# Pads on two queues awaited per expert, causal masks in the maximum, band masks as quarters

## The chip, the cores and the metric

The kernel runs on one core of a Trainium2 chip. The metric is device microseconds (us) of one execution; lower is better. Engines are named as in the profile: PE is TensorE's matmuls and PEld its weight loads, DVE is VectorE, ACT is ScalarE, POOL is GpSimd, SP is SyncE, and SPq is SP's queue of DMA issues.

## What is computed

The reference is a chain of six layers over 16 sequences of 256 tokens of 128 numbers, each with a residual: a half-weighted block (an attention without a mask, and one of eight experts per token behind it), a causal attention, the same block again, a layer of shared and routed experts (two of eight per token), an attention within windows, and the expert layer once more. Cut to what the change touches:

```python
# attention of layer 0 (16 heads): causal
scores = einsum('bhqd,bhkd->bhqk', q, k) * scale - slopes * rel
scores = where(pos[None, :] > pos[:, None], finfo.min, scores)
out = softmax(scores) @ v
# attention of layer 1 (64 keys around each query, same sequences): band
band = (j >= c) & (j < c + WIN)
scores = where(band, scores, -inf)
# experts: argmax (layer 0) or top 2 of a softmax (layer 1), then
y = relu(hn2 @ w1[e] + b1[e]) @ w2[e] + b2[e]
```

## The kernel before

The work runs in phases with a barrier of all engines between them: loading, attention 0 (16 items), experts 1, attention 2 (32 items: 16 causal, then 16 of the layer-0 block), experts 3, routing 4, experts 5, attention 6 (16 items with the band), experts 7 and a last sum.

**Attention phases.** An item is 256 tokens. The program is a software pipeline of bodies, each of eight rounds u = 0 to 7, one round for two of the 16 heads. In a round PE runs `first` (scores with queries on the partitions, into `first_ps`, which has one copy), DVE takes the row maxima of it (`first_maximum`), and PE runs `second` (the same scores turned, less the maximum that came back through the transposed `mT` and a DMA into `q`), ACT takes its exponential, and PE multiplies it with the values. The next `first` waits for the maximum of the one before it. Into fixed rounds the rest of the pipeline is laid: projections, transposes, layer norm, `combine` and `divide` on DVE, routing. POOL cuts q and k in three parts, SP sends these out and in again and carries `mT`.

The causal kind masks `first` in two ways. For the first query tile (128 queries by 128 keys) DVE's `tensor_tensor_reduce` adds `after` (a 128 x 128 mask) and takes the maximum, once for each of two heads (L1139). For the second query tile PE first writes the mask into the score bank by a matmul `after` with the identity (L1296), the scores are accumulated on it in two pieces of 128 keys (L1302), and a plain `reduce_max` of 512 columns takes the maxima (L1142). `second` opens with `quarters` (L1278): four 64 x 64 matmuls write the mask from `halves`.

The band kind opens both `first` and `second` with `masks` (L1284): two matmuls of 128 x 128 with 320 columns each, identity by mask. Its maximum is a `reduce_max` of 640 columns (L1144).

**Ends of phases.** Routing scatters token rows into `rows`, one region per expert (POOL, L702). At the end of attention 0, attention 2, routing 4 and attention 6, `Table.fill` on DVE (L760 to L781) copies the counts to `padrow` first, then works out the table of blocks in ten dependent steps. SP's `pad` waits for `padrow`, loads eight registers from it and issues eight DMAs that write a padding block behind each expert's rows (L791); `settle` waits until all eight have landed. Then comes the barrier, and SP begins the next phase: it reads a block's place from the table (L1709) and loads the block (`x_in`, L1710); PE's first transpose (L1766) waits for that. In experts 7 the first 32 blocks are the shared ones, loaded by L1706 without a table.

Of the kernel before, what the change touches and what calls it, by code (L numbers as in the profile page):

```python
# [25 lines left out]
U16 = mybir.dt.uint16  # L26
# [79 lines left out]
class Kind:  # L106


    def __init__(self, name):
# [12 lines left out]
        if self.causal:  # L122
            self.first_pieces[1:] = [(1, 0, P, P), (1, P, P, 2 * P)]
# [17 lines left out]
def allocate(nc, ctx, t):  # L141
# [19 lines left out]
    c.after = sb("after", [P, P], BF16)  # L161
    c.halves = sb("halves", [P, 2, P], BF16)
    c.mhalf = sb("mhalf", [P, 4], F32)
# [102 lines left out]
def load_behind(nc, c, t, sp, i):  # L266
# [461 lines left out]
class Table:  # L728
# [5 lines left out]
    def __init__(self, ph, c, layer):  # L734
# [11 lines left out]
        self.padded = ph.count("padded", 16 * E)  # L746
# [37 lines left out]
    def pad(self, nc, sp, t):  # L784

        sp.wait_ge(self.padrow_ready.sem, self.padrow_ready.after(0))
        _, rows = nc.values_load_multi_w_load_instructions(
            self.c.padrow[0:1, 0:EXPERTS], engines=[mybir.EngineType.SP], min_val=0, max_val=SPARE - P,
            skip_runtime_bounds_check_because="a region's last free slot lies before the spare blocks")
# [21 lines left out]
def attention_phase(nc, c, t, n, parts):  # L811
# [5 lines left out]
    with ExitStack() as ctx:  # L817
# [13 lines left out]
        masked = ph.sb("masked", [P, 2, P], BF16)  # L831
# [47 lines left out]
        def _(sp):  # L879
# [78 lines left out]
            blocks_of.pad(nc, sp, t)  # L958
            blocks_of.settle(sp)
# [36 lines left out]
        def _(act):  # L996
# [75 lines left out]
            for i in bodies:  # L1072
                for u in range(8):
# [27 lines left out]
                    if u == 6 and routed(i - 5):  # L1101
                        routed(i - 5).double(nc, act, (i - 5) % SEQS, (i - 5) % DEEP)

        @block.vector
        def _(dve):
# [22 lines left out]
            def first_maximum(g, u):  # L1128
# [140 lines left out]
        def _(pe):  # L1269
            reader = {}  # L1270

            def quarters():

                for low in range(2):
                    for h in range(2):
                        rows, to = slice(HALF * h, HALF * h + HALF), slice(HALF * low, HALF * low + HALF)
                        out = second_ps[to, h, :].rearrange("p (b q) -> p b q", b=2)[:, :, 0:P]
                        nc.tensor.matmul(out, c.idb[rows, rows], spread(c.halves[rows, low, :], 2, 1), start=True,  # L1278
                                         stop=False)
# [7 lines left out]
            def first(g, u):  # L1287
# [6 lines left out]
                if kind.causal:  # L1294
                    for h in range(2):
                        nc.tensor.matmul(first_ps[:, h, 2 * P:3 * P], c.idb[:, :], c.after[:, :], start=True, stop=False)  # L1296
                if kind.band:
                    masks(kind, first_ps, MASK_AT[kind.name][0])
                for qt, lo, count, at in kind.first_pieces:
                    for h in range(2):  # L1300
                        half = slice(HALF * h, HALF * h + kind.score_k1)
                        ins = nc.tensor.matmul(first_ps[:, h, at:at + count], c.q[half, r, u, qt * P:(qt + 1) * P],  # L1302
                                               c.k[half, r, u, lo:lo + count], start=kind.full, stop=kind.full or at + count == kind.first_width)
                ins.then_inc(first_done.sem, 1)

            def second(g, u):
# [161 lines left out]
def route_phase(nc, c, t, n):  # L1468

    with ExitStack() as ctx:  # L1470
# [14 lines left out]
        def _(sp):  # L1485
# [7 lines left out]
            blocks_of.pad(nc, sp, t)  # L1493
            blocks_of.settle(sp)
# [52 lines left out]
        def _(act):  # L1547
            for i in bodies:
# [7 lines left out]
                rt.gate_exp(nc, act, i - 1, (i - 1) % ROWS_DEEP)  # L1556

# [32 lines left out]
def moe_phase(nc, c, t, n, layer, shared):  # L1590
# [8 lines left out]
    with ExitStack() as ctx:  # L1599
# [17 lines left out]
        staged = [ph.count(f"staged{w}", 1) for w in range(ups)]  # L1617
        block = ph.block()
# [84 lines left out]
        def _(sp):  # L1703
            def load(b):
# [3 lines left out]
                else:  # L1708
                    at = sp.value_load(c.table[0:1, 0, b - shared:b - shared + 1], min_val=0, max_val=SLOTS - P)  # L1709
# [24 lines left out]
        def _(pe):  # L1734
# [3 lines left out]
            pe.wait_ge(c.biases, 16 * (3 * (1 + CHUNKS) + 4))  # L1738
# [111 lines left out]
def lay_out(inputs):  # L1850
# [28 lines left out]
    def down(w):  # L1879
# [19 lines left out]
        floor, pads, over_partitions((np.arange(TILES) * P).astype(f32), np.arange(72).astype(f32))], axis=1)  # L1899
# [11 lines left out]

    halves = np.stack([np.concatenate([causal.T[HALF * low:HALF * low + HALF]] * 2) for low in range(2)], axis=1)

# [23 lines left out]
    for n in range(3):  # L1937
# [9 lines left out]
        "pick": half(pick.reshape(P, FF)), "tri": half(q[:, None] < q[None, :]), "mask": half(mask), "after": half(causal), "halves": half(halves), "qpos": half(qpos), "kpos": half(kpos),  # L1947
# [16 lines left out]
```

## Time and profile before

| | us |
|---|---|
| median of three runs | 2149.62 |
| lowest and highest run | 2144.97, 2149.75 |
| the profiled execution | 2142.42 |
| its span, first to last instruction | 2140.6 |

Over the span PE is busy 1779.0 us (83%), DVE 1329.4 (62%), ACT 1063.3 (50%), POOL 814.7 (38%); the mean granted clock of PE is 0.931 of full speed. These shares are averages over phases with different limits. The phases are read one by one: by windows, by the order of the rows within a round, and, at the ends of phases, by what happens between the last PE work of one phase and the first of the next.

### The profile page before, as it was taken

To read this page: it belongs to the slowest core of one execution; us is meant where nothing else is said; L and a number is where in the kernel's file an instruction comes from. 1 tells how busy PE (TensorE), PEld (TensorE's weight loads), DVE (VectorE), ACT (ScalarE), POOL (GpSimd) and SP (SyncE) were. 2 spreads that over 40 slices of the span, in tenths; PEclk is the share of its full clock that TensorE was granted. 3 is DMA by queue.
4 is the path that set the end of the run, shared out by engine and by line. 5 is a ranking of instruction groups with operands and counts; after the bars stand their busy time and mean duration, and the time that the engine had idled before them with its cause. 6 is when DMAs were issued, how large, how long until landed. Compare 5 with 4: busy or idle time off the path is not lost. (4 is left out here: it accounts for less than half of the span.)

```text
span 2140.6 us, 53252 instructions
## 1 busy us (share of the span) xinstructions
PE 1779.0 (83%) x19256; PEld 1345.2 (63%) x19256; DVE 1329.4 (62%) x4271; ACT 1063.3 (50%) x1898; POOL 814.7 (38%) x1124
## 2 busy tenths in 40 slices
PE   2788875948999888887788979995899995999994
PEld 1354544934666545444787869993355553999994
DVE  4799963226777689885327944444588886234445
ACT  1577762414666677775335634441355553234441
POOL 4455522433232345542345733332245544003331
PEclk7899997968999999998899989997799997999997
DMA  6455521233444434330224311113344431101114
GB/s 142 105 134 130 127 61 45 64 87 98 122 107 112 103 92 111 110 105 13 60 56 125 97 53 49 49 49 93 95 120 125 126 95 48 34 21 50 50 49 137
DMA packets 215881, 184.69 MB, mean 86 GB/s; under 512 B 25393, under 2 KB 190513, under 8 KB 215610
## 3 DMA queue, kind: packets, MB, share of 16 engines
q1 hardware_dynamic: 193144, 148.56, 27.4%
q0 software_dynamic: 13184, 27.42, 4.0%
q10 hardware_dynamic: 9298, 5.31, 0.8%
q8 instruction: 160, 2.62, 0.5%
q14 instruction: 95, 0.78, 0.1%
HBM read 98.71 MB, written 84.62 MB: 86 GB/s over the span
## 5 line engine op out<-in xcount | busy, mean ns | idle before, releaser
L1003 ACT ACTIVATE prob<-ps 128x1024 f32<-128x1024 f32 (+2 forms) x512 | 454.5, 888 | 314.3 <-PE ps L1322 311.6
L1144 DVE TENSOR_REDUCE m<-ps 128x4 f32<-128x1024 f32 (+1 forms) x384 | 416.9, 1086 | 126.8 <-PE ps L1302 123.4
L1726 POOL DMA_INDIRECT outs<-y,x_in x220 | 210.8, 958 | 497.2 <-DVE y L1671 496.6
L1758 PE MATMUL ps<-xT,ws 128*128 128x128 f32 x2896 | 362.6, 277 | 0.8 <-ACT ws L1700 0.8
L1758 PEld LDWEIGHTS ps<-xT,ws 128*128 128x128 f32 x2896 | 350.8, 194 | 3.4 <-issue 1.1
L1653 DVE TENSOR_TENSOR hidT<-sg,ps 128x512 f32<-128x512 f32 x174 | 119.5, 687 | 290.5 <-ACT sg L1680 290.5
L1774 PE MATMUL ps<-w,hidT 128*128 (+1 forms) x2016 | 266.6, 275 | 1.2 <-DVE hidT L1653 1.2
L1340 PE MATMUL ps<-prob,v 128*32 128x256 f32 (+4 forms) x4608 | 248.1, 335 | 0.4
L1774 PEld LDWEIGHTS ps<-w,hidT 128*128 128x128 f32 x2016 | 245.0, 192 | 1.7 <-issue 1.6
L1302 PE MATMUL ps<-k,q 48*128 48x256 bf16 (+2 forms) x2304 | 191.8, 256 | 58.8 <-DVE m L1144 48.7
L1680 ACT ACTIVATE sg<-ps 128x512 f32<-128x512 f32 x174 | 103.9, 597 | 273.6 <-PE ps L1758 273.6
L1322 PE MATMUL ps<-q,k 55*128 55x256 bf16 (+2 forms) x2304 | 185.6, 248 | 27.6 <-DMA q<-mT 19.0
L1302 PEld LDWEIGHTS ps<-k,q 48*128 48x128 bf16 (+1 forms) x2304 | 67.8, 96 | 188.0 <-DVE m L1144 95.6
L1340 PEld LDWEIGHTS ps<-prob,v 128*32 128x32 f32 x4608 | 124.1, 110 | 62.9 <-issue 22.6
L1322 PEld LDWEIGHTS ps<-q,k 55*128 55x128 bf16 x2304 | 82.1, 95 | 103.7 <-issue 36.1
L1284 PE MATMUL ps<-mask,idb 128*128 128x320 bf16 x512 | 118.3, 314 | 27.5 <-DVE m L1144 21.1
L1671 DVE COPY y<-ps 128x128 f32<-128x128 f32 x220 | 62.9, 286 | 118.2 <-PE ps L1778 115.9
L1660 DVE COPY ws<-w 128x512 f32 x220 | 91.9, 419 | 36.1 <-issue 25.7
L1766 PE MATMUL ps<-idf,x_in 128*128 128x128 f32 x252 | 70.7, 280 | 51.9 <-DMA x_in<-rows 51.9
L1139 DVE CUSTOM_DVE_ANT_0 masked<-ps,after 128x128 bf16<-128x128 f32 x256 | 63.8, 287 | 76.3 <-PE ps L1302 76.3
L702 POOL DMA_INDIRECT rows<-rows_6a,s_idx_6a x64 | 63.9, 999 | 93.5 <-DVE gates L682 78.8
L1685 ACT ACTIVATE hidT<-ps 128x512 f32<-128x512 f32 x78 | 46.6, 597 | 96.9 <-PE ps L1758 94.5
(300 smaller groups left out, 3123.2 us busy)
## 6 DMA issues: line engine op xcount, KB each, us to landing
parts<-part SPq DMA_DIRECT2D x128, 192.0 KB
q<-parts SPq DMA_DIRECT2D x128, 192.0 KB, 3.5
k<-parts SPq DMA_DIRECT2D x128, 192.0 KB, 4.4
parts<-part SPq DMA_DIRECT2D x128, 128.0 KB
x_in<-rows SPq DMA_DIRECT2D x220, 66.0 KB, 1.9
parts<-part SPq DMA_DIRECT2D x128, 64.0 KB
w<-in_w SPq DMA_DIRECT2D x16, 384.0 KB, 3.6
w<-in_w SPq DMA_DIRECT2D x16, 256.0 KB, 5.2
```

Source lines behind the costliest of these rows:

```text
L1003: nc.scalar.activation(prob[:, unit % 4, :, 0:width], second_ps[:, :, 0:width], ACT.Exp, scale=SCALE).then_inc(exp_done.sem, 1)
L1144: ins = nc.vector.reduce_max(m[:, :, :, u], first_ps[:, :, 0:kind.first_width].rearrange("p h (t k) -> p t h k", t=2), AX)
L1284: nc.tensor.matmul(ps[:, h, 0:kind.width], c.idb[:, :], c.mask[:, at:at + kind.width], start=True, stop=False)
L1302: ins = nc.tensor.matmul(first_ps[:, h, at:at + count], c.q[half, r, u, qt * P:(qt + 1) * P], c.k[half, r, u, lo:lo + count], start=kind.f ...
L1322: ins = nc.tensor.matmul(second_ps[:, h, at:at + count], c.k[half, r, u, kt * P:(kt + 1) * P], c.q[half, r, u, lo:lo + count], start=kind. ...
L1340: ins = nc.tensor.matmul(pv_ps[32 * h:32 * h + 32, to:to + count], c.v[:, g % VDEEP, kt, 4 * j + h, :], prob[:, (2 * j + h // 2) % 4, h % ...
L1653: nc.vector.tensor_tensor(hidT[:, (i + 1) % 2, :], sg[:, (i + 1) % 2, :], up_ps[(i + 1) % 2][1], ALU.mult).then_inc(hid_done.sem, 1)
L1660: nc.vector.tensor_copy(ws[:, b % 3, w, :], up_weights(expert, w, b)).then_inc(staged[w].sem, 1)
L1680: ins = nc.scalar.activation(sg[:, (i + 1) % 2, :], up_ps[(i + 1) % 2][0], ACT.Silu)
L1726: nc.gpsimd.indirect_dma_start(out=c.outs[:, :], out_offset=bass.IndirectOffsetOnAxis(ap=x_in[:, i % TURN, D:D + 1].bitcast(I32), axis=0), ...
L1758: ins = nc.tensor.matmul(up[w][:, f * P:(f + 1) * P], weights[:, f * P:(f + 1) * P], xT[:, (i + 1) % 4, :], start=bool(layer), stop=bool(l ...
L1774: ins = nc.tensor.matmul(y_ps[i % 2], hidT[:, i % 2, f * P:(f + 1) * P], c.w[:, bass.ds(e * stride + (ups * FF + f * D), D)], start=f == 0 ...
```

## The change

Three edits. (1) `pad` is run twice: SP issues the blocks of the even experts and ACT those of the odd ones, each after its own wait for `padrow` and its own register loads. `settle` is gone; each expert has a semaphore, and SP waits for the one of expert b ahead of the load of routed block b, for b below 8. The first threshold of the block count is -1 in place of 0, so that every expert has at least one block. (2) For causal items the `after` matmuls are gone, the second query tile's scores are written in one piece of 256 keys, and all four maxima are `tensor_tensor_reduce` with a mask `steps` (128 columns for the first tile, 256 for the second). (3) For the band, `second` opens with four quarter matmuls of 320 columns from `sides`. The new `steps` replaces `after` in one load in body 5 of attention 0, and `sides` is one load more there.

```diff
-            self.first_pieces[1:] = [(1, 0, P, P), (1, P, P, 2 * P)]
+            self.first_pieces[1:] = [(1, 0, 2 * P, P)]
...
-        sp.dma_start(c.after[:, :].bitcast(U16), t["after"]).then_inc(c.biases, 16)
+        sp.dma_start(c.steps[:, :].bitcast(U16), t["steps"]).then_inc(c.biases, 16)
         sp.dma_start(c.halves[:, :, :].bitcast(U16), t["halves"]).then_inc(c.biases, 16)
+        sp.dma_start(c.sides[:, :, :].bitcast(U16), t["sides"]).then_inc(c.biases, 16)
...
-        for e in range(EXPERTS):
-            sp.dma_start(self.c.rows[bass.ds(rows[e], P), :], t["pads"][e * P:(e + 1) * P, :]).then_inc(
-                self.padded.sem, 16)
-
-    def settle(self, sp):
-
-        sp.wait_ge(self.padded.sem, self.padded.after(0))
+        for e in experts:
+            eng.dma_start(self.c.rows[bass.ds(rows[e], P), :], t["pads"][e * P:(e + 1) * P, :]).then_inc(
+                self.c.padded[e], 16)
...
-            blocks_of.pad(nc, sp, t)
-            blocks_of.settle(sp)
+            blocks_of.pad(nc, sp, mybir.EngineType.SP, t, range(0, EXPERTS, 2))
...
+            blocks_of.pad(nc, act, mybir.EngineType.Activation, t, range(1, EXPERTS, 2))
...
-                        at = kind.first_at[qt]
-                        if kind.causal and qt == 0:
-                            for h in range(2):
-                                nc.vector.tensor_tensor_reduce(masked[:, h, :], first_ps[:, h, 0:P], c.after[:, :], 1.0,
-                                                               -BIG, ALU.add, ALU.max, m[:, 0, h, u:u + 1])
-                        else:
-                            ins = nc.vector.reduce_max(m[:, qt, :, u], first_ps[:, :, at:at + kind.keys[qt][1]], AX)
+                        at, count = kind.first_at[qt], kind.keys[qt][1]
+                        for h in range(2):
+                            ins = nc.vector.tensor_tensor_reduce(
+                                masked[:, h, at:at + count], first_ps[:, h, at:at + count], c.steps[:, P * (1 - qt):2 * P],
+                                1.0, -BIG, ALU.add, ALU.max, m[:, qt, h, u:u + 1])
...
+                        if kind.causal:
+                            out = second_ps[to, h, :].rearrange("p (b q) -> p b q", b=2)[:, :, 0:P]
+                            opening = spread(c.halves[rows, low, :], 2, 1)
+                        else:
+                            out, opening = second_ps[to, h, 0:kind.width], c.sides[rows, low, :]
+                        nc.tensor.matmul(out, c.idb[rows, rows], opening, start=True, stop=False)
...
-                if kind.causal:
-                    for h in range(2):
-                        nc.tensor.matmul(first_ps[:, h, 2 * P:3 * P], c.idb[:, :], c.after[:, :], start=True, stop=False)
...
-                if kind.causal:
-                    quarters()
-                if kind.band:
-                    masks(kind, second_ps, MASK_AT[kind.name][1])
+                if not kind.full:
+                    quarters(kind)
...
+                    if b - shared < E:
+
+                        sp.wait_ge(c.padded[b - shared], 16)
                     at = sp.value_load(c.table[0:1, 0, b - shared:b - shared + 1], min_val=0, max_val=SLOTS - P)
...
-        floor, pads, over_partitions((np.arange(TILES) * P).astype(f32), np.arange(72).astype(f32))], axis=1)
+        floor, pads, over_partitions(np.concatenate([[-1], np.arange(1, TILES) * P]).astype(f32), np.arange(72).astype(f32))], axis=1)
...
+    steps = np.concatenate([np.zeros((P, P)), causal], axis=1)
+    sides = np.stack([np.concatenate([seen[HALF * low:HALF * low + HALF]] * 2) for low in range(2)], axis=1)
```

PE, a causal round with the projections behind it, before: mask, first scores (k, q), quarters, second scores (q, k), projections.

```order
L1296 MATMUL ps<-after,idb 128x128 x2
L1302 MATMUL ps<-k,q 128x128 x6
L1278 MATMUL ps<-halves,idb 64x2x128 x4
L1322 MATMUL ps<-q,k 128x128 x6
L1392 MATMUL ps<-nT,wqkv 128x256 x2
L1402 MATMUL ps<-wqkv,nT 128x128 x2
```

The same round on PE after:

```order
L1298 MATMUL ps<-k,q 128x128 x2
L1298 MATMUL ps<-k,q 128x256 x2
L1278 MATMUL ps<-halves,idb 64x2x128 x4
L1316 MATMUL ps<-q,k 128x128 x6
L1386 MATMUL ps<-nT,wqkv 128x256 x2
L1396 MATMUL ps<-wqkv,nT 128x128 x2
```

Two matmuls of 128 columns are gone, and the four pieces of the second tile are two of twice the width; nothing else moved.

SP, from the last pad of attention 0 to the first block of experts 1, before (the names behind waits are semaphores):

```order
L791 ISA
L791 DMA rows<-in_pads 16x1056
L817 UNCONDITIONAL_BRANCH [waits padded_0]
L1702 UNCONDITIONAL_BRANCH [waits barrier_Pool_Activation_PE_DVE_SP_release]
L1709 TENSOR_LOAD table [waits prefilled]
L1709 ISA x2
L1710 ISA
L1710 DMA x_in<-rows 128x132
```

The same place on SP after:

```order
L793 ISA
L793 DMA rows<-in_pads 16x1056
L815 UNCONDITIONAL_BRANCH
L1697 UNCONDITIONAL_BRANCH [waits barrier_Pool_Activation_PE_DVE_SP_release]
L1707 TENSOR_LOAD table [waits padded0_0,prefilled]
L1707 ISA x2
L1708 ISA
L1708 DMA x_in<-rows 128x132
L1707 TENSOR_LOAD table [waits padded1_0]
```

The wait for the landed pads went from ahead of the barrier to behind it, one expert at a time. ACT has now, at its own end of the phase, behind its last transposes:

```order
L1015 ACTIVATE onT<-ps,col 128x256 [waits onT_done_0]
L569 ACTIVATE hT_0a<-ps,col 128x256 [waits hT_done_0a] x2
L789 TENSOR_LOAD padrow [waits padrow_ready_0]
L793 ISA
L793 DMA rows<-in_pads 16x1056
```

The register load and four such issues, which SP alone had before, stand on ACT's queue too.

## Rows read from the trace of the kernel before

**Rows 1.** Windows: from:to, length, busy us of each engine, clock, DMA, GB/s.

```profile
500.00:750.00 250.00, 235.85 (x3658) 148.95 (x3659) 183.49 (x753) 156.59 (x259) 75.81 (x105) 0.99 0.44 109
800.00:950.00 150.00, 124.93 (x1511) 74.86 (x1506) 136.04 (x326) 110.44 (x165) 83.69 (x143) 1.00 0.39 106
```

**Rows 2.** Timeline, end of attention 0: start, length, engine, line, operation, idle before.

```profile
340.39 5.62 SPq L791 DMA_DIRECT2D rows<-in_pads  x8
340.71 0.96 POOL L702 DMA_INDIRECT rows<-rows_0a,s_idx_0a  x1 [0.30 <-issue]
...
343.46 0.17 DVE L781 COPY run<-bc 128x8 f32<-128x8 f32 x1
349.01 2.59 SPq L1710 DMA_DIRECT2D x_in<-rows  x3
...
350.96 0.45 PE L1766 MATMUL ps<-idf,x_in 128*128 128x128 f32 x1 [12.64 <-DMA x_in<-rows]
```

**Rows 3.** One line, L791, same end: issue ns min/median/max, and landing.

```profile
L791 SPq DMA_DIRECT2D rows<-in_pads x8: 517/517/652, 340.4 to 345.5; - x8
...
DMA to landing us min/median/max: 2.1/2.2/2.4
```

**Rows 4.** Timeline at the ends of routing 4 and attention 6; L702's landing.

```profile
1247.01 0.96 POOL L702 DMA_INDIRECT rows<-rows,s_idx  x1 [0.30 <-issue]
...
1253.10 1.50 SPq L1710 DMA_DIRECT2D x_in<-rows  x2
...
1811.10 5.62 SPq L791 DMA_DIRECT2D rows<-in_pads  x8
...
1814.77 0.95 POOL L702 DMA_INDIRECT rows<-rows_6a,s_idx_6a  x1 [0.30 <-issue]
...
1818.86 1.32 SPq L1706 DMA_DIRECT2D x_in<-rows  x3
...
DMA to landing us min/median/max: 2.3/2.6/3.2
```

**Rows 5.** Timeline of one causal round (u = 3), PE's loads and DVE.

```profile
601.75 0.12 PEld L1296 LDWEIGHTS ps<-after,idb 128*128 128x128 bf16 x2 [0.20 <-DVE m L1142]
...
601.97 0.17 PEld L1302 LDWEIGHTS ps<-k,q 54*128 54x128 bf16 x6
...
602.24 0.11 PEld L1278 LDWEIGHTS ps<-halves,idb 64*64 64x64 bf16 x4
...
602.36 0.29 DVE L1139 CUSTOM_DVE_ANT_0 masked<-ps,after 128x128 bf16<-128x128 f32 x1 [0.34 <-PE ps L1302]
602.48 0.17 PEld L1322 LDWEIGHTS ps<-q,k 55*128 55x128 bf16 x6
...
602.57 0.28 DVE L1139 CUSTOM_DVE_ANT_0 masked<-ps,after 128x128 bf16<-128x128 f32 x1
...
602.78 0.69 DVE L1142 TENSOR_REDUCE m<-ps 128x2 f32<-128x512 f32 x1
```

**Rows 6.** Timeline, starts of later rounds: u = 4, u = 0, next u = 3.

```profile
604.05 0.21 PEld L1296 LDWEIGHTS ps<-after,idb 128*128 128x128 bf16 x2
...
611.67 0.13 PEld L1296 LDWEIGHTS ps<-after,idb 128*128 128x128 bf16 x2 [0.64 <-issue]
...
617.16 0.12 PEld L1296 LDWEIGHTS ps<-after,idb 128*128 128x128 bf16 x2 [0.20 <-DVE m L1142]
```

**Rows 7.** Lines by form, band phase, DVE: busy us, mean ns, idle before.

```profile
L1144 DVE TENSOR_REDUCE m<-ps 128x4 f32<-128x640 f32 x112 | 91.9, 821 | 43.2 <-PE ps L1302 41.3 <-issue 0.5
```

**Rows 8.** Waits, 500 to 735: us in total, times, longest.

```profile
PEld ps L1278 <- DMA q<-mT: 3.0, 3, 2.0
```

**Rows 9.** Timeline of the band: masks of `second`, its scores, a later `first`.

```profile
1643.60 0.12 PEld L1284 LDWEIGHTS ps<-mask,idb 128*128 128x128 bf16 x2
...
1643.98 0.11 PEld L1322 LDWEIGHTS ps<-q,k 55*128 55x128 bf16 x4 [0.26 <-issue]
...
1646.23 0.11 PEld L1284 LDWEIGHTS ps<-mask,idb 128*128 128x128 bf16 x2 [0.90 <-DVE m L1144]
```

More of the change, by code:

```diff
@@ L160, in allocate @@
     c.mask = sb("mask", [P, MASKS], BF16)
-    c.after = sb("after", [P, P], BF16)
+    c.steps = sb("steps", [P, 2 * P], BF16)
     c.halves = sb("halves", [P, 2, P], BF16)
+    c.sides = sb("sides", [P, 2, 320], BF16)
     c.mhalf = sb("mhalf", [P, 4], F32)
@@ L745, in __init__ @@
         self.padrow_ready = ph.count("padrow_ready", 1)
-        self.padded = ph.count("padded", 16 * E)
+        c.padded = [ph.nc.alloc_semaphore(f"padded{e}_{ph.n}") for e in range(E)]
     def fill(self, nc, dve):
@@ L782, in fill, with pad @@
         table.end()
-    def pad(self, nc, sp, t):
-        sp.wait_ge(self.padrow_ready.sem, self.padrow_ready.after(0))
+    def pad(self, nc, eng, engine, t, experts):
+        eng.wait_ge(self.padrow_ready.sem, self.padrow_ready.after(0))
         _, rows = nc.values_load_multi_w_load_instructions(
-            self.c.padrow[0:1, 0:EXPERTS], engines=[mybir.EngineType.SP], min_val=0, max_val=SPARE - P,
+            self.c.padrow[0:1, 0:EXPERTS], engines=[engine], min_val=0, max_val=SPARE - P,
             skip_runtime_bounds_check_because="a region's last free slot lies before the spare blocks")
-        for e in range(EXPERTS):
-            sp.dma_start(self.c.rows[bass.ds(rows[e], P), :], t["pads"][e * P:(e + 1) * P, :]).then_inc(
-                self.padded.sem, 16)
-    def settle(self, sp):
-        sp.wait_ge(self.padded.sem, self.padded.after(0))
+        for e in experts:
+            eng.dma_start(self.c.rows[bass.ds(rows[e], P), :], t["pads"][e * P:(e + 1) * P, :]).then_inc(
+                self.c.padded[e], 16)
 class Run:
@@ L830, in attention_phase @@
         prob = ph.sb("prob", [P, 4, 2, 512])
-        masked = ph.sb("masked", [P, 2, P], BF16)
+        masked = ph.sb("masked", [P, 2, 3 * P], BF16)
         oT = ph.sb("oT", [P, GROUPS, SEQ])
@@ L1270, in _, with quarters @@
             reader = {}
-            def quarters():
+            def quarters(kind):
                 for low in range(2):
@@ L1276, in quarters @@
                         rows, to = slice(HALF * h, HALF * h + HALF), slice(HALF * low, HALF * low + HALF)
-                        out = second_ps[to, h, :].rearrange("p (b q) -> p b q", b=2)[:, :, 0:P]
-                        nc.tensor.matmul(out, c.idb[rows, rows], spread(c.halves[rows, low, :], 2, 1), start=True,
-                                         stop=False)
+                        if kind.causal:
[4 more added lines that the diff above has]
+                        nc.tensor.matmul(out, c.idb[rows, rows], opening, start=True, stop=False)
             def masks(kind, ps, at):
@@ L1302, in first @@
                         ins = nc.tensor.matmul(first_ps[:, h, at:at + count], c.q[half, r, u, qt * P:(qt + 1) * P],
-                                               c.k[half, r, u, lo:lo + count], start=kind.full, stop=kind.full or at + count == kind.first_width)
+                                               c.k[half, r, u, lo:lo + count], start=not kind.band, stop=not kind.band or at + count == kind.first_width)
                 ins.then_inc(first_done.sem, 1)
@@ L1492, in _ @@
                     sp.dma_start(c.w[:, piece], t["w1"][:, piece]).then_inc(c.weights, 16)
-            blocks_of.pad(nc, sp, t)
-            blocks_of.settle(sp)
+            blocks_of.pad(nc, sp, mybir.EngineType.SP, t, range(0, EXPERTS, 2))
         @block.gpsimd
@@ L1556, in _ @@
                 rt.gate_exp(nc, act, i - 1, (i - 1) % ROWS_DEEP)
+            blocks_of.pad(nc, act, mybir.EngineType.Activation, t, range(1, EXPERTS, 2))
         @block.tensor
@@ L1617, in moe_phase @@
         staged = [ph.count(f"staged{w}", 1) for w in range(ups)]
+        ph.sems.extend(c.padded)
         block = ph.block()
@@ L1737, in _ @@
             pe.wait_ge(c.weights, 16 * (SEQS + layer * SEQS))
-            pe.wait_ge(c.biases, 16 * (3 * (1 + CHUNKS) + 4))
+            pe.wait_ge(c.biases, 16 * (3 * (1 + CHUNKS) + 5))
             pe.wait_ge(c.shared_weights, 16)
@@ L1910, in lay_out @@
                            band(0, 0, 160, P).T, band(96, P, 160, P).T], axis=1)
+    steps = np.concatenate([np.zeros((P, P)), causal], axis=1)
     halves = np.stack([np.concatenate([causal.T[HALF * low:HALF * low + HALF]] * 2) for low in range(2)], axis=1)
+    seen = mask[:, 2 * P + 320:]
+    sides = np.stack([np.concatenate([seen[HALF * low:HALF * low + HALF]] * 2) for low in range(2)], axis=1)
     def thirds(x):
@@ L1946, in lay_out @@
         "b0": biases, "idf": ident, "idb": half(ident),
-        "pick": half(pick.reshape(P, FF)), "tri": half(q[:, None] < q[None, :]), "mask": half(mask), "after": half(causal), "halves": half(halves), "qpos": half(qpos), "kpos": half(kpos),
+        "pick": half(pick.reshape(P, FF)), "tri": half(q[:, None] < q[None, :]), "mask": half(mask), "steps": half(steps), "halves": half(halves), "sides": half(sides), "qpos": half(qpos), "kpos": half(kpos),
     }
```

## The prediction, on record before the kernel ran

> **What bounds the kernel now.** I read the windows first. In the causal half of attention 2 PE is busy 235.85 of 250 us at a clock of 0.99; in the unmasked half 124.93 of 150 [rows 1]. So PE is near its limit in the masked stages, but the share alone does not say that every microsecond taken from PE is won. For that I read single rounds in order of time.
>
> In a causal round [rows 5] PE's `first` starts at 601.75, DVE's maxima start at 602.36, 0.61 later, and take until 603.47 (602.78 + 0.69). Meanwhile PE has `second` and whatever else the round holds. If that is short, PE waits for DVE ("0.20 <-DVE m L1142" in front of a `first` [rows 5, 6]); if it is long, DVE waits for PE. So the stage changes hands from round to round, and each edit is worth what it takes from the side that is late in that round.
>
> The third reading is the ends of phases. At the end of attention 0 DVE is done with the table at 343.63 (343.46 + 0.17), yet the first block is fetched only at 349.01 and PE stands idle for 12.64 us [rows 2]. What ends last there are the pads: eight issues from 340.4 to 345.5, that is 0.73 apart, and 2.2 us to landing [rows 3], so the last lands at 347.7. The first `x_in` follows 1.3 later, through the barrier and the table read.
>
> **Edit 1, pads.** It removes the wait for the landing from the barrier's path and halves the issue chain on SP. Next late at the end of attention 0 are DVE (343.63) and the second scatter of POOL, issued at 340.71 [rows 2]; such scatters land 2.6 us after issue [rows 4], so at 343.3. With the same 1.3 behind the barrier the first `x_in` goes at 344.9 instead of 349.0: 4.1 us. SP's fourth pad is now issued at 340.4 + 3 x 0.73 = 342.6 and landed by 344.8. The first load waits only for expert 0, landed at 342.6; the loads follow 0.86 apart (2.59 for three [rows 2]), so the seventh, which needs SP's last pad, would go at 350: the waits cost nothing. Behind them on SP stand only later loads of the same loop. On ACT nothing is queued behind the pads but the barrier, and ACT has been without work for long there; its loads of eight registers and four issues are not shown by any row. If ACT is as quick as SP, it is through by 343.1 (342.6 + 0.5) and hidden by DVE; if it starts 1 us later than SP, it would reach the barrier at 344.1 and cost 0.5 at each end. Attention 2 ends in the same pattern, and I count 4.1 again.
>
> At the end of routing 4 the load was at 1253.10, so the pads had landed at about 1251.8. But POOL's last scatter is issued only at 1247.01 and lands at 1249.6 [rows 4], later than anything else: the gain is 2.2. At the end of attention 6 the pads land at 1811.10 + 5.62 - 0.52 + 2.2 = 1818.4, and the last scatter at 1814.77 + 2.6 = 1817.4 [rows 3, 4]: 1.0. Sum 4.1 + 4.1 + 2.2 + 1.0 = **11.4**; between 8 (ACT late by 1 us, scatters landing after 3.2) and 13 (clear of both).
>
> **Edit 2, causal.** PE loses the two `after` matmuls, 0.22 us a round (601.75 to 601.97 [rows 5]); merging pieces leaves the number of columns as it was. On DVE one `reduce_max` of 512 columns becomes two `tensor_tensor_reduce` of 256. The trace has that operation only at 128 columns: 0.29 us, the next starting 0.21 behind it [rows 5]. A plain reduction costs 0.69 at 512 columns and 0.82 at 640 [rows 5, 7], 1.02 ns a column; this line gives 0.30 at 128, just what the custom operation takes. So I take 0.42 for 256 columns, with the next start 0.34 behind. DVE's part of a round is then 0.21 + 0.21 + 0.34 + 0.42 = 1.18 in place of 0.21 + 0.21 + 0.69 = 1.11: 0.07 more. Bounds: nothing more than before, if the operation's slope were flatter, and 0.39 more, if the four calls ran end to end (2 x 0.29 + 2 x 0.42 + 0.08, 1.50).
>
> Now round by round, in a body of 15.41 us (601.75 to 617.16 [rows 5, 6]). Round 3 holds the projections and is PE's own: -0.22. Rounds 4 to 7 (604.05 to 611.67) are two chains on DVE, maximum, `combine` or `divide`, maximum, with one `first` of PE in each: -0.22 + 2 x 0.07 = -0.08 each. Rounds 0 and 1 go through PE and ACT: -0.22 together. Round 2 is the bare loop PE, DVE, PE: -0.22 + 0.07 = -0.15. Together -0.75 a body. The last bodies of the causal half are already held by POOL's layer norm for the items that follow, so I count 13 of 16: -9.8. I take 1.3 off for the chain through SP: PE waits three times, 3.0 us in all, for the `mT` transfer [rows 8], and a faster body makes that wait longer at such places. **-8.5**. Bounds: -28 if all 128 rounds were PE's own (0.22 each), +10 from the rival below.
>
> **Edit 3, band.** The mask pair ahead of `second` takes 0.38 (1643.60 to 1643.98 [rows 9]). Quarters of 256 columns take 0.24 (602.24 to 602.48 [rows 5]); at 320 columns that is 0.30 in proportion, or 0.28 if a part of it is fixed. I take 0.09 saved a round. DVE is busy without a gap from round 3 to round 0 and PE waits for it there (0.90 at 1646.23 [rows 9]); only about three rounds of eight, those with projections and transposes, are PE's own. 16 bodies x 3 x 0.09 = **-4.3**, between 0 and -18 (128 x 0.14).
>
> **The loads.** `sides` adds one DMA issue on SP in body 5, where the unmasked bodies hang on SP's chain: one issue, 0.52 [rows 3], **+0.5**.
>
> **Sum.** -11.4 - 8.5 - 4.3 + 0.5 = -23.7. On the profiled execution's 2142.4 this gives 2118.7. That execution lies 7.2 us under the median of 2149.6, so the median after should be near **2126**.
>
> **Rivals.**
> (a) DVE takes the bound of the causal half. If each call with an accumulator holds the next until it has ended, a round on DVE is 0.39 longer, the five links with a maximum (two in each chain, one in the bare loop) turn -0.75 into -1.17 + 5 x 0.39 = +0.8 a body, +10 in 13 bodies, and the sum is -11.4 + 10 - 4.3 + 0.5 = -5, **2144**. Against it: the second call starts 0.21 behind a first that lasts 0.29, and the reduction again 0.21 behind [rows 5]. The Trainium skill, page "VectorE: DVE Perf Modes", section "The DRAIN you can't avoid", says that the next operation does not start until the pipe is empty, and in the same section that one that isn't held starts earlier; the rows here show the second kind, at 128 columns. By the first rule the time would be that of this rival. Chance 12%.
> (b) Edit 1 does not do what it says: ACT gets to its pads late, or the barrier still waits for something as late as the pads. If a third of the 11.4 is left, the sum is -16 and the time **2133**. For it: no row shows ACT issuing there. Against it: ACT has no work left. Chance 12%.
> (c) More rounds are PE's own than I counted, as 235.85 busy of 250 [rows 1] suggests. With -15 for the causal half and -10 for the band the sum is -36: **2114**. Against it stand the waits for DVE in rows 5, 6 and 9. Chance 10%.
> (d) Slower: the granted clock falls in the causal half because PE has less to do. A body's 14.5 us of PE work (15.41 x 235.85/250) becomes 12.8, 87% of 14.7; at half the clock it would be 25.5, some 11 us more a body. A little over two of 16 bodies at the lower level (1.2 instead of 2.4 GHz) would eat the whole gain, four would give **2170**. Against it: the unmasked half runs at 1.00 with 83% busy [rows 1]. Chance 3%.
>
> **How the numbers follow.** Forecast 63%, with 2118 to 2135 as its own range: it takes in a causal half held more by the `mT` chain (-4.5 there instead of -8.5: 2130) and the spread of runs of about 5 us. The range of 8 in 10 takes in (b) and most of (c): 2110 to 2141. Outside stay (a), (d) and the tail of (c). A measurement of this kernel can tell about 0.3%, 6.4 us, from no change, so faster means below 2143.2 and slower above 2156.1. Faster: all of the forecast, (b) and (c), and half of (a), 0.91; same: the other half of (a) with a little of (b)'s tail, 0.06; slower 0.03.
>
> **What would show it.** At the ends of phases: first `x_in` about 1.3 behind DVE's last step, PE's idle time ahead of L1766's successor near 8.5 instead of 12.64; pads of ACT beginning within 1 us of SP's. In the causal half: no matmul with `after`, four calls on DVE at 0.29, 0.29, 0.42, 0.42, starts 0.21, 0.21 and 0.34 apart, a body of 14.7. If the starts are 0.29 and 0.42 apart, (a) holds. In the band: 0.29 between the first quarter and the scores of `second`, and a body shorter by about 0.27. The forecast is wrong if the body of the causal half stays above 15, if the clock falls below 0.95 there, or if the barrier follows the pads as before.

## The result

The changed kernel takes 2120.28 us in the median (2119.17 to 2129.07), the kernel before in the same series 2147.30 (2143.64 to 2149.75): a ratio of 0.9885, 95% interval 0.9853 to 0.9916, so 18 to 32 us faster. The forecast was 2126 with 2110 to 2141. The two profiled executions differ by 22.6 us in span (2140.6 and 2118.0), where the sum of the prediction was 23.7. The total came out as forecast; two of its terms did not, in opposite directions. Of the runs below, one of the kernel with the band's edit alone (2255.18 us at a mean granted clock of 0.81) is left out of its median.

Stage by stage, in us, from one profiled execution of each. An end of phase runs from DVE's copy of `padrow` to the first `x_in`. Attention 2 is counted from its first cast of maxima on DVE (`mb`) and split at the cast of the last causal item; its first body thus stands in the row of experts 1.

| stretch | before | after | difference | forecast |
|---|---|---|---|---|
| attention 0, with loading | 339.2 | 340.5 | +1.3 | +0.5 |
| four ends of phases | 9.8, 9.7, 9.7, 8.9 | 5.9, 6.1, 7.7, 7.6 | -10.9 | -11.4 |
| experts 1 | 137.1 | 136.3 | -0.8 | 0 |
| attention 2, causal half | 234.2 | 232.3 | -2.0 | -8.5 |
| attention 2, unmasked half | 298.2 | 294.5 | -3.7 | 0 |
| experts 3, routing 4, experts 7, last sum | 537.0 | 537.4 | +0.3 | 0 |
| experts 5 and attention 6 | 556.8 | 549.8 | -7.0 | -4.3 |

**End of attention 0, after.** The timeline there, against [rows 2]:

```profile
341.65 2.73 ACTq L793 DMA_DIRECT2D rows<-in_pads  x4
341.74 2.91 SPq L793 DMA_DIRECT2D rows<-in_pads  x4
342.05 0.95 POOL L704 DMA_INDIRECT rows<-rows_0a,s_idx_0a  x1 [0.30 <-issue]
...
344.82 0.16 DVE L783 COPY run<-bc 128x8 f32<-128x8 f32 x1
346.41 2.64 SPq L1708 DMA_DIRECT2D x_in<-rows  x3
...
348.35 0.45 PE L1764 MATMUL ps<-idf,x_in 128*128 128x128 f32 x1 [8.69 <-DMA x_in<-rows]
```

ACT begins 0.09 ahead of SP; both have made their issues before DVE's last two steps, and the first block follows 1.5 behind the last write of the table (344.90). PE's idle time is 8.69 in place of 12.64. The pads themselves land later than before, which no longer matters here (the row of line 793, against [rows 3]):

```profile
DMA to landing us min/median/max: 2.5/2.8/3.1
```

**A causal round, after.** The same round as in [rows 5], PE's weight loads and DVE:

```profile
613.02 0.11 PEld L1298 LDWEIGHTS ps<-k,q 54*128 54x128 bf16 x4 [0.27 <-DVE m L1136]
613.29 0.11 PEld L1278 LDWEIGHTS ps<-halves,idb 64*64 64x64 bf16 x4 [0.16 <-issue]
613.40 0.29 DVE L1136 CUSTOM_DVE_ANT_0 masked<-ps,steps 128x128 bf16<-128x128 f32 x1
613.52 0.17 PEld L1316 LDWEIGHTS ps<-q,k 55*128 55x128 bf16 x6
613.62 0.29 DVE L1136 CUSTOM_DVE_ANT_0 masked<-ps,steps 128x128 bf16<-128x128 f32 x1
...
613.83 0.42 DVE L1136 CUSTOM_DVE_ANT_0 masked<-ps,steps 128x256 bf16<-128x256 f32 x1
...
614.17 0.42 DVE L1136 CUSTOM_DVE_ANT_0 masked<-ps,steps 128x256 bf16<-128x256 f32 x1
```

From the first load to the first call on DVE it is 0.38 where it was 0.61. The calls take 0.29, 0.29, 0.42, 0.42 and start 0.22, 0.21 and 0.34 apart, as forecast.

**The causal bodies.** DVE casts the maxima once a body (`mb`), so twelve casts span eleven bodies. Before and after, with the starts of the first and last cast:

```profile
L1125 DVE CAST mb<-m x12: 180/181/368, 519.1 to 688.7; 128x32 bf16<-128x32 f32 x12
```

```profile
L1123 DVE CAST mb<-m x12: 181/181/457, 516.3 to 682.7; 128x32 bf16<-128x32 f32 x12
```

169.6 and 166.4 us: 15.42 a body before, 15.13 after. Seven of the eleven after take 14.93 or less; single ones take 16.07, 15.46 and 15.39. The longest of them, in SP's, ACT's and PE's rows:

```profile
561.36 4.77 SPq L901 DMA_DIRECT2D parts<-part  x6
...
562.44 0.37 ACT L1025 ACTIVATE mT<-ps 16x256 bf16<-16x256 bf16 x1 [1.05 <-PE ps L1350]
...
566.17 0.52 SPq L938 DMA_DIRECT2D q<-mT  x1
...
567.98 0.11 PEld L1278 LDWEIGHTS ps<-halves,idb 64*64 64x64 bf16 x4 [1.31 <-DMA q<-mT]
```

The transposed maxima are ready at 562.81, but SP sends them only at 566.17, behind six issues of `parts`, and PE stands 1.31 us. One of the six took 2.22 us where most take 0.48:

```profile
L901 SPq DMA_DIRECT2D parts<-part x72: 359/483/2224, 499.9 to 670.5; - x72
```

Such a held issue comes up in the four longest of the eleven bodies: `mT` is sent 3.36, 2.79, 2.67 and 2.44 us after it is ready, and these bodies take 16.07, 15.46, 15.39 and 15.11. In the others it is sent 1.6 to 1.8 after, and none is over 14.93. So a delay of up to some 2.2 us costs a body nothing, and what exceeds that lengthens it. Before the change, delays of 2.43 and 2.34 stand among the eleven bodies too, and those bodies take no more than the rest, 15.42. The delays are not new; the shorter body has less room for them. In the waits from 495 to 730 the line of PE's wait for `mT` has grown from the 3.0 us in three waits of [rows 8] to:

```profile
PEld ps L1278 <- DMA q<-mT: 6.9, 7, 1.9
```

**The band, after.** The opening of `second` and its scores, against [rows 9]:

```profile
1642.15 0.11 PEld L1278 LDWEIGHTS ps<-sides,idb 64*64 64x64 bf16 x4
...
1642.41 0.11 PEld L1316 LDWEIGHTS ps<-q,k 55*128 55x128 bf16 x4
```

0.26 in place of 0.38: the four quarters of 320 columns cost 0.02 more than those of 256, and the load of the scores' weights no longer stands 0.26 idle ahead. A steady body of the band takes 17.57 in place of 18.04.

### The profile page after: what moved, and what is told of

The parts are those of the page before. It is cut to its first block and busy times, and to the rows that moved or that the text cites. A ratio compares the mean times of both kernels' runs of the same rounds, so it can differ in the third digit from the quotient of the medians.

```text
span 2118.0 us, 53146 instructions
## 1 busy us (share of the span) xinstructions
PE 1750.8 (83%) x19000; PEld 1323.8 (63%) x19000; DVE 1337.5 (63%) x4655; ACT 1064.2 (50%) x1898; POOL 815.6 (39%) x1124
## 3 DMA queue, kind: packets, MB, share of 16 engines
q8 instruction: 158, 2.59, 0.6%
## 5 line engine op out<-in xcount | busy, mean ns | idle before, releaser
L1000 ACT ACTIVATE prob<-ps 128x1024 f32<-128x1024 f32 (+2 forms) x512 | 455.2, 889 | 297.9 <-PE ps L1316 294.2
L1298 PE MATMUL ps<-k,q 48*128 48x256 bf16 (+3 forms) x2048 | 192.8, 268 | 88.3 <-DVE m L1140 48.4
L1298 PEld LDWEIGHTS ps<-k,q 48*128 48x128 bf16 (+1 forms) x2048 | 60.5, 95 | 233.8 <-DVE m L1140 97.9
L1136 DVE CUSTOM_DVE_ANT_0 masked<-ps,steps 128x128 bf16<-128x128 f32 (+1 forms) x512 | 151.9, 353 | 63.7 <-PE ps L1298 61.9
L1655 DVE COPY ws<-w 128x512 f32 x220 | 91.9, 419 | 26.4 <-issue 15.9
L704 POOL DMA_INDIRECT rows<-rows_6a,s_idx_6a x64 | 64.0, 1000 | 90.9 <-DVE gates L684 76.3
L1695 ACT ACTIVATE ws<-w 128x512 f32 x142 | 89.7, 631 | 4.9 <-issue 4.9
```

Of the source, the lines that this page charges most:

```text
L1000: nc.scalar.activation(prob[:, unit % 4, :, 0:width], second_ps[:, :, 0:width], ACT.Exp, scale=SCALE).then_inc(exp_done.sem, 1)
L1136: ins = nc.vector.tensor_tensor_reduce(masked[:, h, at:at + count], first_ps[:, h, at:at + count], c.steps[:, P * (1 - qt):2 * P], 1.0, -B ...
L1655: nc.vector.tensor_copy(ws[:, b % 3, w, :], up_weights(expert, w, b)).then_inc(staged[w].sem, 1)
```

## The experiments

The theory after the result: the ends of phases pay as forecast; in the causal half a part of the gain is given back because the `mT` transfer stands behind six issues on SP. The rival: the stages' times scatter by chance of their transfers, and the terms can't be read from one execution. First each edit alone, on the kernel before.

**The pads alone.** The first edit's lines and nothing else.

> Only the first edit, on the kernel before: pads on two queues, awaited per expert. Theory (the ends of phases pay alone): from a table's last step to the first x_in 1.5, 1.7, 2.2 and 2.2 us at the four ends instead of 5.5, 5.3, 4.2 and 3.5, 10.9 us in all; causal body 15.42, band body 18.04 and the time of attention 0 as before; about 2136.5 where the kernel before has 2147.3. Rival (the stages behind the ends gain too, since PE idles less ahead of them): experts 1 and attention 2 shorter by over 2 us with no other edit, and 2133 or less.

Measured: 2132.40 against 2148.48 us, ratio 0.9932 (0.9908 to 0.9956). The four ends take 5.7, 5.9, 7.7 and 7.6 us, 11.1 less than before, and the span is 11.4 less. Experts 1 and attention 2 together take 671.0, before 669.5: the stages behind gain nothing, and the rival falls, though the time is one that it had named (2133 or less). The interval allows 9 to 20 us; the profile accounts for 11, and the rest of the 16 between the medians stays open.

**The causal masks alone.**

> Only the second edit, on the kernel before: causal masks in the maximum. Theory: steady body 14.93 instead of 15.42, in most bodies; some bodies longer by 0.5 to 1.1 because PE waits for the mT transfer, so that attention 2 gives 3 to 5 us and the time is about 2143. Rival (the long bodies of the changed kernel were chance): no body over 15.1 among the steady ones, 6 to 7 us, 2141 or less. Waits for the mT transfer would stay near the 3 us of before in the rival and double in the theory.

Measured: 2142.57, ratio 0.9970 (0.9956 to 0.9985), 5.9 by the medians. The shortest steady body is 14.92, but bodies of 15.33, 15.26, 16.13 and 15.31 stand between; eleven bodies average 15.15. The waits for the `mT` transfer from 500 to 700 are 4.8 us in six, where the kernel before has 0.5 in one. That is the theory. The long bodies are again those with a late `mT`: 3.46, 2.66, 2.58 and 2.55 us after it is ready, for 16.13, 15.33, 15.31 and 15.26.

**The band's quarters alone.**

> Only the third edit, on the kernel before: quarters for the band's second mask, and the load of sides in attention 0. Theory: band body 17.57 instead of 18.04, 7 us in attention 6; attention 0 longer by about 1.3 through the added load; together about 2141.5. Rival (attention 0 was longer by chance of its transfers): attention 0 longer by 0.5 or less, 2140.5.

Measured: 2142.01, ratio 0.9963 (0.9940 to 0.9986). The band body is 17.58, and attention 6 (from its first cast) is 297.1 us, before 304.9. Attention 0 took 344.6, 5.4 more than before and more than either theory said; in the run with the pads alone, which has no added load, it took 340.1, and with the causal masks alone, which has none either, 341.8. Attention 0 scatters by more than the load could cost, so its total does not tell the price. The body in which the loads are issued (around 117 us) and the next one take together 32.52 before and 32.39 and 32.23 in the two runs above; with the load it is 32.78 here and 32.58 in the changed kernel. A price of 0.5 doesn't show there; 0.2 may.

**SP alone issues the pads**, with the waits per expert kept.

```diff
-            blocks_of.pad(nc, sp, mybir.EngineType.SP, t, range(0, EXPERTS, 2))
+            blocks_of.pad(nc, sp, mybir.EngineType.SP, t, range(EXPERTS))
-            blocks_of.pad(nc, act, mybir.EngineType.Activation, t, range(1, EXPERTS, 2))
```

> The changed kernel, but SP issues all eight pads; the waits per expert stay. Theory (at the ends SP's issue time becomes the last): last issue some 2.8 us later than now, so the first x_in 1.5 us later at the ends of attention 0 and 2, 0.7 at the end of routing 4, nothing at the end of attention 6; about 2124 against 2120 for the changed kernel. Rival (the waits per expert alone do it and the second queue is worth nothing): first x_in as in the changed kernel, 2120. A third: loads of the later experts wait for their pads and the stage behind starts slowly; then the seventh and eighth x_in would be more than 1.1 us behind the one before.

Measured: 2130.40, ratio 0.9902 (0.9868 to 0.9935). The end of attention 0:

```profile
342.54 5.62 SPq L793 DMA_DIRECT2D rows<-in_pads  x8
345.62 0.17 DVE L783 COPY run<-bc 128x8 f32<-128x8 f32 x1
349.77 0.37 SPq L1706 DMA_DIRECT2D x_in<-rows  x1
```

SP is through with its issues at 348.16, 2.4 behind DVE, and the first block follows at 349.77. From the last write of the table to the first `x_in` the four ends take 4.1, 4.0, 2.8 and 2.7 us; with ACT 1.5, 1.7, 2.2 and 2.2; before 5.5, 5.3, 4.2 and 3.5. So of 10.9 us, 6.0 are ACT's issues and 4.9 the wait that moved behind the barrier. The expectation had put the issue time too low: the first `x_in` comes 2.6, 2.3, 0.6 and 0.5 later than with ACT, where 1.5, 1.5, 0.7 and 0 were expected. The third theory falls: at the end of attention 0 all pads have landed by 349.72, ahead of the first load. (The seventh load follows 1.49 behind the sixth; such a gap stands in the kernel before too, at the eighth.) The time is 10 above the changed kernel by the medians, 4 by the ratios; of the 11.5 in span, 6.0 are these ends and the rest lies in stages that the edit doesn't touch, 3.9 of it in the causal half, where single bodies scatter.

**The mT transfer between the two halves of the parts.** If the long bodies come from SP's order, they should go when only that order changes.

```diff
                 if alive(i - 1):
-                    store_parts(i - 1)
+                    store_parts(i - 1, 0)
                 if alive(i - 3):
                     sp.wait_ge(mT_taken.sem, mT_taken.after(i - 3))
                     sp.dma_start(c.q[MAX_ROW:HALF + MAX_ROW + 1:HALF, (i - 3) % DEEP, :, :], mT[:, :]).then_inc(
                         max_in.sem, 16)
+                if alive(i - 1):
+                    store_parts(i - 1, 1)
```

> The changed kernel, but SP sends the mT transfer between the two halves of the parts instead of behind all six. Theory (the long bodies of the causal half, and part of the unmasked ones, hang on the mT transfer behind SP's six issues): causal bodies 14.93 nearly without exception, PE's waits for the mT transfer in 500 to 700 down from 6 us to under 1, 2 to 4 us there; the unmasked bodies, about 16.3 in the median, near 15.9; together 10 to 15 us, about 2107. Rival (chance collisions of transfers make the long bodies, or DVE holds the unmasked ones): bodies of 15.3 to 16.1 stay and the unmasked median moves by less than 0.1; 2117 to 2122.

Measured: **2103.81**, ratio 0.9792 (0.9770 to 0.9813), 16.5 under the changed kernel by the medians and 17.0 by the spans; 10 to 15 were expected. Attention 0 gives 4.7 of it, the causal half 4.3, the unmasked half 5.1. The twelve casts, eleven bodies of 14.93:

```profile
L1124 DVE CAST mb<-m x12: 181/181/448, 511.1 to 675.3; 128x32 bf16<-128x32 f32 x12
```

No wait for the `mT` transfer is left, neither there nor among the unmasked items, where PE waited 14.3 us before and 11.8 after the change in 740 to 960. The unmasked body is 15.96 or 15.97 in the nine of the steady part but for one of 16.31, where these nine went from 15.95 to 17.71 before the change and to 16.93 after it. An unmasked body in SP's rows of this run:

```profile
829.48 0.37 ACT L1026 ACTIVATE mT<-ps 16x256 bf16<-16x256 bf16 x1 [0.59 <-PE ps L1351]
830.19 1.44 SPq L900 DMA_DIRECT2D parts<-part  x3
831.67 0.51 SPq L937 DMA_DIRECT2D q<-mT  x1
832.29 2.42 SPq L900 DMA_DIRECT2D parts<-part  x3
```

In ten of the eleven causal bodies SP now sends `mT` 0.03 us after it is ready, where it was 1.6 to 3.4. Of the rival, half is right: which issue is held, and in which body, looks like chance, and why one is held is not shown. But it lengthens a body only through the order of the queue.

**The mT transfer ahead of all parts.**

> The changed kernel, but SP sends the mT transfer ahead of all six parts. In the unmasked bodies the transposed maxima are there before POOL's cut is done, so theory: at least as good there as with the transfer between the halves. In the causal bodies they come some 1.5 us after the cut, so all six parts go 2 us later; theory: the operands still come in time (they are used a body later) and the causal body stays 14.93; rival: the first round then waits for operands and the causal body is over 15.3.

Measured: 2102.78 in a single run; unmasked body 15.96, causal body 14.93, no waits. Being later costs the parts nothing that shows; the rival falls.

**Plain maxima in the causal half**, which cuts DVE's part of a round.

```diff
-                        at, count = kind.first_at[qt], kind.keys[qt][1]
-                        for h in range(2):
-                            ins = nc.vector.tensor_tensor_reduce(
-                                masked[:, h, at:at + count], first_ps[:, h, at:at + count], c.steps[:, P * (1 - qt):2 * P],
-                                1.0, -BIG, ALU.add, ALU.max, m[:, qt, h, u:u + 1])
+                        at = kind.first_at[qt]
+                        ins = nc.vector.reduce_max(m[:, qt, :, u], first_ps[:, :, at:at + kind.keys[qt][1]], AX)
```

> The changed kernel, but the causal maxima are plain reductions of 2x128 and 2x256 columns without a mask (this leaves the mask out of the maximum alone, which only shifts the exponential). DVE's part of a round falls from 1.20 to about 1.03. Theory (the changed causal rounds 2, 4, 5, 6 and 7 are held by the loop through DVE): shortest causal body 14.93 - 5 x 0.17, near 14.1 to 14.4; but PE's waits for the mT transfer grow beyond 6 us, so that only 2 to 5 us of 6 to 8 arrive; about 2117. Rival (PE or ACT holds these rounds): shortest body above 14.8 and 2120.

Measured: 2112.17, ratio 0.9823 (0.9800 to 0.9846). The shortest steady body is 14.42, so DVE's part does hold these rounds; but five of the eleven are 14.9 to 15.9, and they average 14.76:

```profile
L1123 DVE CAST mb<-m x12: 182/391/630, 521.0 to 683.4; 128x32 bf16<-128x32 f32 x12
```

Waits for the `mT` transfer from 500 to 700 are 6.7 us in seven. The shorter body waits more, as the theory says (4.7 us in five in the changed kernel). The gain of 8.1 by the medians is more than it said, and the trace can't account for it: the profiled execution was the slowest of four (2120.93), with 1.6 less in the causal half and 3.1 more in attention 0.

**Both**, the transfer between the halves and plain maxima.

> The changed kernel with both: the mT transfer between the halves and plain maxima in the causal half (the mask is left out of the maximum alone). Theory (two links of one chain): the gains add and more, since the shorter body is no longer given back: causal median near 14.3 with no long bodies, 6 to 9 us under the run with the transfer between the halves alone. Rival: the causal body stays near 14.9, no gain over that run.

Measured: **2095.56**, ratio 0.9753 (0.9731 to 0.9774): 8.2 under the run with the transfer alone, 24.7 under the changed kernel. It beats both, and the two gains add (16.5 and 8.1); "and more" doesn't show. All eleven bodies take 14.42 to 14.52, though `mT` is sent 1.6 to 1.9 late in three of them: that is within their room.

```profile
L1124 DVE CAST mb<-m x12: 377/377/627, 508.3 to 667.0; 128x32 bf16<-128x32 f32 x12
```

**Each edit undone where no body waits for the transfer.** Now the terms can be read with less scatter. The kernel is that with the transfer between the halves (2103.81).

> The run with the mT transfer between the halves, with the second edit (causal masks) undone: what that edit is worth when no body waits for the mT transfer. Theory: causal body 15.43 instead of 14.92 in every steady one, 0.51 x 13 = 6.6 us, about 2110.5 against 2103.8. Rival (the edit is worth only the 3 to 4 us seen with the old order of transfers, since other bodies give it back): 2107 or less.

Causal masks undone: 2114.26, ratio 0.9818 (0.9801 to 0.9834). The body is 15.43:

```profile
L1124 DVE CAST mb<-m x12: 180/181/394, 514.5 to 684.2; 128x32 bf16<-128x32 f32 x12
```

The causal half takes 236.8 instead of 228.0: 8.8 us, of which 5.5 are these eleven bodies, 1.1 the two behind them and 2.2 the two ahead of them. The first 6.6 are what was expected. The two ahead scatter by as much from run to run (the first takes 16.9 to 19.7 over all kernels here), so their 2.2 is not shown to be the edit's.

> The same run, with the third edit undone, the load of sides too. Theory: band body 18.05 instead of 17.58, attention 6 longer by 7 to 8 us. On attention 0, two theories: the one load more costs 0.5 us of SP's chain there, so attention 0 is 0.5 shorter than 335.8; or it is covered once the mT transfer no longer stands behind SP's issues, and attention 0 stays within 0.1. Time about 2111.

Band undone: 2113.85, ratio 0.9820 (0.9801 to 0.9839). Body 18.04, attention 6 303.0 instead of 296.1: 6.9 us. The steady bodies of attention 0 are 15.95 to 15.97 in both, the one in which the loads are issued among them, so the added load costs nothing there. The whole of attention 0 differed by 2.3 the other way, all of it outside those bodies.

> The same run, with the first edit undone: SP alone issues the pads and all are waited for ahead of the barrier. Theory: 5.4, 5.4, 4.2 and 3.5 us from a table's last step to the first x_in instead of 1.4, 1.8, 2.0 and 2.1, 11 us, about 2115. Rival (of the 16 us by which the first edit alone was faster in the median, more than the ends' 11 are its own): 2119.

Pads undone: 2114.89, ratio 0.9822 (0.9805 to 0.9838). The four ends take 38.0 us instead of 27.0: 11.0. The rival (more than the ends) falls.

By the medians each undone edit costs 10 to 11 us; by the ratios, since the kernel before was at 2155.22 in that series and at 2147.13 in the other, 5.6 to 6.4, with intervals of 3.6 to 4.6 each way on each of the two ratios that are subtracted. Neither is exact enough to tell the three edits apart; the stretches of the profiles (8.8, 6.9, 11.0) lie between.

## Why the prediction was right, and where not

**Pads: right in size, and in all successors but one.** 11.4 forecast, 10.9 in the changed kernel, 11.1 alone, 11.0 with the other order on SP. DVE's table was named for the end of attention 0, and POOL's last scatter for the end of routing 4 with a gain of only 2.0; both fit. At the end of attention 2 the last was not DVE's table but the scatter (L704's row with the landing is for the two there):

```profile
1010.97 0.96 POOL L704 DMA_INDIRECT rows<-rows_2b,s_idx_2b  x1 [0.30 <-issue]
...
1013.62 0.20 DVE L780 SCALAR_TENSOR_TENSOR table<-start,row 128x39 int32<-128x39 f32 x1
...
DMA to landing us min/median/max: 2.4/2.8/3.2
```

It landed 3.24 after its issue, at 1014.21, 0.39 behind the table, and the first `x_in` followed 1.31 later. The prediction had the landing at 2.6. With the pads on one queue it is 2.4 to 2.6 there, with two queues 3.0 to 3.9 in all such runs that show it. What no row had shown, ACT's register loads, took ACT no longer than SP. One reading of [rows 2] was off without harm: the loads of `x_in` start 1.1 apart, not 0.86, since 2.59 spans two steps and one issue.

**Causal, DVE's side: right.** The line through the two plain reductions gave the custom operation's price at 256 columns (0.42, measured 0.42) and its next start (0.34, measured 0.34). Rival (a) is out: a call of 0.42 at 256 columns is followed 0.34 behind its start. The Trainium skill's page "VectorE: DVE Perf Modes" (section "The DRAIN you can't avoid") has a next operation wait for an empty pipe, but also one that isn't held start earlier. The trace agrees with the second, at 256 columns as at 128. The sum of (a) had a slip that changes nothing else: without DVE's 0.07 a body loses 1.10 on PE, not 1.17.

**Causal, PE's side: over-sized in two rounds.** Between the starts of the k, q matmuls, rounds 0 to 7 took 1.86, 1.83, 1.79, 2.40, 1.79, 2.12, 1.79, 1.85 before and 1.64, 1.94, 1.64, 2.28, 1.64, 2.22, 1.64, 1.92 after: together -0.51, where -0.75 was forecast. Round 2 gave the 0.15 of the bare loop, and the two chains of rounds 4 to 7 0.05 and 0.08, where 0.08 each was forecast. The step that failed is the 0.22 for rounds 0 and 1 together and for round 3: measured -0.11 and -0.12. In round 0 the pair's 0.22 was won, and round 1 lost it again: `second` there waits 0.23 us for ACT ("0.23 <-ACT prob L1000" ahead of L1278 at 610.02), where no idle time of PE stands before. What is left comes from the `first` that ends rounds 1 and 3. There `first` follows matmuls of the full 128 rows. Before, PE at the start of round 2:

```profile
615.17 0.38 PE L1383 MATMUL ps<-idf,n_2a 128*128 128x128 f32 x2
615.39 0.27 PE L1296 MATMUL ps<-after,idb 128*128 128x128 bf16 x2
615.60 0.34 PE L1302 MATMUL ps<-k,q 54*128 54x128 bf16 x6
```

After, the same place:

```profile
611.07 0.38 PE L1377 MATMUL ps<-idf,n_2a 128*128 128x128 f32 x2
611.39 0.34 PE L1298 MATMUL ps<-k,q 54*128 54x128 bf16 x4
```

From the transposes to the k, q scores it was 0.43 and is 0.32: the mask pair cost 0.11 there, not 0.22. Of the pair's 0.22, half was a start that the scores now pay themselves. What makes that start is not tried apart.

**Causal, the chain through SP: mis-sized, and the main error.** The prediction's own sign of being wrong, a causal body above 15, came up: the eleven average 15.13, where 14.7 was forecast, though seven of them stay at 14.93 or less. The chain was seen in [rows 8], and 1.3 was taken off for the whole half. In the eleven steady bodies alone it took back 2.2 (166.4 less 11 x 14.93), of 5.4 that the shorter rounds had won. In the runs with the old order of transfers the causal half takes 234.2, 237.9 and 239.0 with the old masks and 232.3, 232.1 and 236.2 with the new: about 3.5 in the mean, and it scatters by 4. What the prediction didn't ask is how much delay a body has room for: more than 2.4 us before, 2.2 after. With the transfer sent earlier the same edit is worth 8.8, but that this is near the 8.5 of the forecast is luck: 6.6 come from bodies that are 0.5 shorter, not 0.75, and 2.2 from first bodies that scatter. The last two causal bodies, left out as held by POOL's layer norm, are among those that gain there (14.85 instead of 15.41).

**Band: under-sized.** The saving is 0.12 a round (0.09 forecast), and not three rounds keep it but four. The rounds took 2.00, 2.45, 1.93, 2.64, 1.93, 3.25, 1.93, 1.90 before and 1.88, 2.33, 1.81, 2.53, 1.81, 3.37, 1.81, 2.02 after: -0.12 in six, +0.12 in rounds 5 and 7, where DVE takes it back. So rounds 4 and 5 together gain nothing, nor do 6 and 7, and rounds 0 to 3 give 0.12 each, 0.47 a body. The prediction counted about three rounds as PE's own; four are.

**The load: over-sized, as far as its own body tells.** 0.5 was forecast. The body in which it is issued takes 16.62 where it took 16.57, and the next 15.96 where it took 15.95. The +1.3 in attention 0 lies within its scatter (339.2 to 344.6 over the kernels with the old order on SP).

**The unmasked half** gave 3.7 that no edit explains; one body before took 18.49 at its start, and its steady bodies wander between 15.9 and 18.3 as long as the `mT` transfer stands behind the parts. Over the kernels with that order it takes 294.4 to 298.6, so this counts as scatter, not as the change's.

So the sum was right by luck in its parts, by errors that cancel: 6.5 us too much for the causal half, against 2.7 too little for the band and 3.7 of scatter in the unmasked half. Rival (b) is out (ACT was on time). Rival (c) is out for the causal half, which gave 2.0 and not 15; for the band it points the right way, with 7.0 where it had 10. Rival (d) is out too: the clock from 500 to 700 is 0.99 with PE at 90%:

```profile
500.00:700.00 200.00, 179.76 (x2634) 105.52 (x2636) 157.49 (x976) 126.60 (x210) 58.98 (x77) 0.99 0.45 112
```

## What to carry to other kernels

When a stage gets shorter, a wait for a transfer that hardly shows today can be the next bound: price it by its slack per body (here 2.2 us behind readiness), not by its present total. The order of a queue is an edit of its own: a small, urgent transfer behind six larger ones held the causal half, the unmasked one and attention 0, and moving it was worth 16.5 us, where the three edits together gave 27. And read what an operation costs from the rows of each place where it stands: a mask pair of 0.22 was worth 0.11 where half of it was a start that the next matmuls then paid.

## What the runs showed of the hardware that I had not expected

The custom masked maximum takes the same 0.42 for 256 columns as the plain reduction of 256 (0.421 in the run with both), so the mask adds nothing to a call of that size; what costs is two calls of 256 in place of one of 512 (0.34 + 0.42 against 0.69). Pads sent through two queues land 2.8 us after issue at the end of attention 0, through one 2.2; a scatter beside them at the end of attention 2 lands after 3.24 in place of 2.48. Single issues of `parts` on SP took up to 2.22 us where the median is 0.48, and why isn't shown. From the first weight load to that of the scores, four 64 x 64 quarters of 320 columns take 0.26, two full matmuls of the same width 0.38.
